# A routed feed-forward cut into three batches and one, with the first part routed inside attention

### Which function is being tuned?

```python
def ffn(h):                      # h: layer norm of x, (4096, 128)
    logits = h @ router_w        # 14 experts
    e = argmax(logits); p = softmax(logits)[e]
    hid = gelu(h @ w1[e] + b1[e])        # 128 -> 256, exact gelu
    return p * (hid @ w2[e] + b2[e])     # 256 -> 128
x = x + 0.5 * ffn(layernorm(x))
x = x + attention(layernorm(x))          # 16 heads of 8, L = 1024, rope, softmax
x = x + 0.5 * ffn(layernorm(x))
```

### Which lines change?

The second feed-forward is no longer a call of the general stage but a class of its own that runs in attention's block. Its tokens are cut into 24 tiles (three batches) and 8 (the last batch), with 37 and 21 blocks. The out projections, norms and logits of the first three batches are spread as extra turns over attention's groups 4 to 14; the first part is routed in group 14 and scattered during group 15. The expert weights are loaded into the places of the query and key stacks once these are read. The first part's blocks start behind attention, and the last batch's projection, norm and routing stand between them. In both feed-forwards the blocks are unrolled, the copied block weights hold the up weights alone (258 of 642 columns), and the down product and its bias read the resident weights at the block's expert, whose number TensorE now loads too. The diff, cut to its core:

```diff
 FC = F // P
 TILES = B * LT
 HT = TILES // 2
+SPLIT = (24, 8)
...
 WX = B2 + D
+SIZES = ((6, 6, 6, 5, 5, 5, 4), (4, 6, 6, 5))
+NB = [sum(sizes) for sizes in SIZES]
+HB_IN = (max(HB, NB[0]), max(HB, NB[1]))
...
     def blocks(eng, step):
-        for k in range(2 * RING):
-            step(k, k)
-        with eng.Fori(1, BLOCKS // (2 * RING)) as it:
...
+    def load_experts(engine, experts, pair, n):
+        _, experts[n:n + 4] = nc.values_load_multi_w_load_instructions(
+            m.block_e[0:1, 2 * RING * pair + n:2 * RING * pair + n + 4], engines=[engine], min_val=0, max_val=E - 1,
...
-            def down(k, i):
+            experts = [None] * (2 * RING)
+            def down(k, n):
+                i, e = n % RING, experts[n]
                 pe.wait_ge(gelu_done, k + 1)
                 if late(k, 2):
                     pe.wait_ge(y_kept, k - 1)
                 for c in range(FC):
-                    last = pe.matmul(yb[i], m.hid[:, i, c, :], m.wblk[:, i, W2 + c * D:W2 + (c + 1) * D],
+                    last = pe.matmul(yb[i], m.hid[:, i, c, :], m.wx[:, e, W2 + c * D:W2 + (c + 1) * D],
                                      start=(c == 0), stop=(c == FC - 1))
                 last.then_inc(y_done, 1)
...
-            for k in range(2 * RING):
-                step(k, k, 0)
-            with pe.Fori(1, BLOCKS // (2 * RING)) as it:
-                for i in range(2 * RING):
-                    step(it * 2 * RING + i, i, it)
+            pe.wait_ge(rt.r, 2 * rt.ROUTING)
+            for k in range(BLOCKS):
+                if k % 4 == 0:
+                    load_experts(mybir.EngineType.PE, experts, k // (2 * RING), k % (2 * RING))
+                step(k, k % (2 * RING), k // (2 * RING))
...
                     dve.wait_ge(y_kept, k - RING + 1)
-                dve.tensor_copy(m.wblk[:, n % RING, :], m.wx[:, experts[n], :]).then_inc(w_copied, 1)
+                dve.tensor_copy(m.wblk[:, n % RING, 0:W2], m.wx[:, experts[n], 0:W2]).then_inc(w_copied, 1)
                 if late(k, DOWN):
                     keep(k - DOWN, (n - DOWN) % (2 * RING), full if (n - DOWN) % RING == 0 else None)
...
-                        load_experts(it, n)
-                    step(it * 2 * RING + n, n, it * 16)
+            for k in range(BLOCKS):
+                pair, n = k // (2 * RING), k % (2 * RING)
+                if n % 4 == 0:
+                    load_experts(mybir.EngineType.DVE, experts, pair, n)
+                step(k, n, 16 * pair if pair else None)
             dve.wait_ge(rt.exped, 2)
...
+class LastFeedForward:
+    UP, DOWN = 2, 4
...
+    def load_weights(self, sp, exp_done):
+        m = self.m
+        sp.wait_ge(exp_done, GH * NC * LT * (NG * B - 2))
+        sp.dma_start(m.up_w[:, :, 0:F], self.w1.rearrange("e p f -> p e f")).then_inc(self.experts_loaded, 16)
+        sp.wait_ge(exp_done, GH * NC * LT * (NG * B - 1))
+        for c in range(FC):
+            sp.dma_start(m.down_w[:, :, c * D:(c + 1) * D], self.w2[:, c * P:(c + 1) * P, :].rearrange("e p d -> p e d"))\
+                .then_inc(self.experts_loaded, 16)
+        sp.dma_start(m.down_w[:, :, FC * D:], self.b2.unsqueeze(0).to_broadcast([P, E, D])).then_inc(self.experts_loaded, 16)
+        sp.wait_ge(self.rt.scattered[0], 16 * SPLIT[0])
+        self.load(sp, 0)
+        self.load(sp, 1)
...
+    def sync(self, sp):
+        m, small = self.m, len(SIZES[0])
+        for n in range(len(self.rounds)):
+            across = n < small <= n + 2
+            if n + 2 < len(self.rounds) and not across:
+                sp.wait_ge(self.block_turned, self.end(n))
+                self.load(sp, n + 2)
+            self.store(sp, n)
+            if across:
+                if n + 2 == small:
+                    sp.wait_ge(self.rt.scattered[1], 16 * SPLIT[1])
+                self.load(sp, n + 2)
+        for i in range(2):
...
+    def gpsimd(self, pool):
+        layer_norm_roots(pool, self.m, self.rt, B - 1)
+        for c in range(SPLIT[0] // 4, TILES // 4):
+            self.rt.scatter(pool, c)
+        rounds = 0
+        for h in range(2):
+            rounds += len(SIZES[h])
+            for i in range(2):
+                pool.wait_ge(self.round_stored[i], 16 * len(range(i, rounds, 2)))
+            for q in range(SPLIT[0] // 4) if h == 0 else range(SPLIT[0] // 4, TILES // 4):
+                self.gather(pool, q)
...
+    def tensor(self, nc, pe, exp_done):
+        m, rt = self.m, self.rt
+        experts = [None] * (2 * RING)
+        pe.wait_ge(exp_done, GH * NC * LT * NG * B)
+        for h in range(2):
+            for i in range(NB[h] + self.DOWN):
+                k = self.first(h) + i
+                if i < NB[h]:
+                    if i == 0:
+                        pe.wait_ge(rt.r, (h + 1) * rt.ROUTING)
+                    if i % 4 == 0:
+                        self.load_experts(nc, mybir.EngineType.PE, experts, h, i)
+                    n, at = self.where[k]
+                    if at == 0:
+                        pe.wait_ge(self.round_loaded[n % 2], 16 * (n // 2 + 1))
+                    if k >= 4:
+                        pe.wait_ge(self.gelu_done, k - 3)
+                    pe.transpose(self.own[k % 4][:, 0:P], m.xblk2[:, n % 2, at, :], m.ident[:, :]).then_inc(self.block_turned, 1)
+                if self.UP <= i < NB[h] + self.UP:
+                    self.up(pe, k - self.UP)
+                if i >= self.DOWN:
+                    self.down(pe, k - self.DOWN, experts[(k - self.DOWN) % len(experts)])
+                if h == 0:
+                    self.last_batch(pe, i)
...
+    def down(self, pe, k, e):
+        m, i = self.m, k % RING
+        pe.wait_ge(self.gelu_done, k + 1)
+        if k >= 2:
+            pe.wait_ge(self.y_kept, k - 1)
+        for c in range(FC):
+            last = pe.matmul(self.yb[k % 2], m.hid2[:, i, c, :], m.down_w[:, e, c * D:(c + 1) * D],
+                             start=(c == 0), stop=(c == FC - 1))
+        last.then_inc(self.y_done, 1)
+    def last_batch(self, pe, i):
+        m, rt = self.m, self.rt
+        if i == HEADS_AT:
+            pe.wait_ge(self.att_turn_free, self.att_turns)
+            for c in range(NC):
+                for t in range(4):
+                    last = pe.transpose(self.late[c][:, t * P:(t + 1) * P], m.attn[:, B - 1, 4 * c + t, :], m.ident[:, :])
+                last.then_inc(self.heads_turned, 1)
+        elif i == HEADS_AT + 2:
+            for c in range(NC):
+                pe.wait_ge(self.heads_kept, c + 1)
+                for t in range(4):
+                    last = pe.matmul(self.late[c][:, t * P:(t + 1) * P], m.pxnT[c][:, t * P:(t + 1) * P], m.wT[:, 3, :],
+                                     start=True, stop=True)
+                last.then_inc(self.out_done, 1)
+        elif i == XN_AT:
+            for c in range(NC):
+                q = NC * (B - 1) + c
+                pe.wait_ge(rt.xn_done, 4 * q + 4)
+                for t in range(4):
+                    last = pe.transpose(self.late[c][:, t * P:(t + 1) * P], m.rows[:, B - 1, 4 * c + t, :], m.ident[:, :])
+                last.then_inc(self.xn_turned, 1)
+        elif i == XN_AT + 2:
+            pe.wait_ge(self.xn_kept, NC)
+            for t in range(LT):
+                last = pe.matmul(rt.part_logits[1][:, t, :], m.fxnT[:, t // 4, t % 4 * P:(t % 4 + 1) * P], m.router[:, :],
+                                 start=True, stop=True)
+            last.then_inc(self.logits_done, 1)
+        elif i == CHOOSE_AT + 1:
+            rt.sum_choices(pe, 1)
...
+    def route_last(self, dve):
+        m, rt, b = self.m, self.rt, B - 1
+        for c in range(NC):
+            dve.wait_ge(self.out_done, c + 1)
+            xs = m.x[:, b, 4 * c:4 * c + 4, :]
+            dve.tensor_tensor(xs, self.late[c].rearrange("p (t d) -> p t d", d=D), xs, ALU.add).then_inc(self.out_added, 1)
+            dve.wait_ge(self.out_added, c + 1)
+            chunk_stats(dve, m, b, c, range(0, 2))
+            yield
+            chunk_stats(dve, m, b, c, range(2, 4))
+        layer_norm_step(dve, m, rt, b)
+        yield
+        yield
+        dve.wait_ge(rt.rstd_done, b + 1)
+        for i in range(LT):
+            normalise_tile(dve, m, b, i, m.rows[:, b, i, :], rt.xn_done)
+            if i == LT // 2 - 1:
+                yield
+        yield
+    def vector(self, nc, dve, pv_done):
+        m, rt = self.m, self.rt
+        experts = [None] * (2 * RING)
+        last = self.route_last(dve)
+        dve.wait_ge(self.experts_loaded, 16 * (2 + FC))
+        dve.wait_ge(self.biases_copied, 1)
+        dve.wait_ge(pv_done, LT * NG * B + 1)
+        for h in range(2):
+            for i in range(NB[h] + self.DOWN):
+                k = self.first(h) + i
+                if i < NB[h]:
+                    if i == 0:
+                        dve.wait_ge(rt.r, (h + 1) * rt.ROUTING)
+                    if i % 4 == 0:
+                        self.load_experts(nc, mybir.EngineType.DVE, experts, h, i)
```

(179 more changed lines are left out.)

393 lines of the change are left out of this document (249 added, 144 removed).

### What did one profiled run look like?

How to read it: one execution, slowest core, us unless ns; L and a number is a source line. 1 busy time by engine, 2 the same in 40 slices (tenths; PEclk the granted TensorE clock), 3 DMA queues, 4 the chain that set the end, 5 groups by cost and what they waited for, 6 DMA issues and landing times. The chain is left out here.

```text
span 1096.3 us, 16515 instructions
## 1 busy us (share of the span) xinstructions
PE 966.1 (88%) x5702; PEld 443.2 (40%) x5702; DVE 884.6 (81%) x1836; ACT 681.5 (62%) x1507; POOL 211.1 (19%) x274
## 2 busy tenths in 40 slices
PE   4479578799999999999999999999999998965980
PEld 3379544113333333333333333333333334444980
DVE  5657679899989989899899898989989984555772
ACT  1168437206777777777777777777777775733860
POOL 2662377400000000000000000000000000137255
PEclk9999878658999999999999999999999999986995
DMA  9944316912102012021020220201202000054544
GB/s 300 236 142 136 90 39 217 277 54 45 46 1 45 14 33 46 1 46 40 7 46 2 45 46 1 46 18 29 45 1 46 2 1 4 1 145 131 156 139 115
DMA packets 96780, 77.63 MB, mean 71 GB/s; under 512 B 14505, under 2 KB 79045, under 8 KB 96709
## 3 DMA queue, kind: packets, MB, share of 16 engines
q1 hardware_dynamic: 92613, 68.32, 23.6%
q0 software_dynamic: 4096, 8.40, 2.6%
HBM read 43.96 MB, written 31.06 MB: 68 GB/s over the span
## 5 line engine op out<-in xcount | busy, mean ns | idle before, releaser
L1107 DVE TENSOR_REDUCE half_maxima<-turn 128x1 f32<-128x512 f32 x1024 | 626.6, 681 | 65.2 <-PE turn L1066 65.2
L1232 ACT ACTIVATE shared<-scores 128x512 f32<-128x512 f32 x1004 | 512.1, 603 | 216.7 <-PE scores L1157 215.7
L1066 PE MATMUL turn<-k_stacks,q_stacks 96*128 96x512 bf16 x1024 | 389.2, 400 | 9.1 <-DMA k_stacks<-k_parts 6.9
L1157 PE MATMUL scores<-q_stacks,k_stacks 99*128 99x512 bf16 x1004 | 360.2, 381 | 2.3 <-ACT shared L1232 1.0
L1066 PEld LDWEIGHTS turn<-k_stacks,q_stacks 96*128 96x128 bf16 x1024 | 100.1, 98 | 252.6 <-DVE half_maxima L1107 154.8
L1157 PEld LDWEIGHTS scores<-q_stacks,k_stacks 99*128 99x128 bf16 x1004 | 97.8, 98 | 130.0 <-ACT shared L1232 72.3
L1171 PE MATMUL av<-shared,v_group 128*32 128x512 f32 x1024 | 123.1, 598 | 0.0
L1171 PE MATMUL av<-shared,rope_tables 128*32 128x512 f32 x1024 | 123.1, 598 | 0.0
L1334 POOL TENSOR_TENSOR maxima_negated<-zeros,maxima 128x32 f32<-128x32 f32 x16 | 4.0, 252 | 477.4 <-DVE maxima L1091 477.4
L380 POOL DMA_INDIRECT attn_tokens<-slots_out,slot_indices x64 | 64.3, 1005 | 74.6 <-DMA slots_out<-scratch 51.5
L263 POOL DMA_INDIRECT slots_in<-attn_tokens,slot_indices x64 | 64.8, 1013 | 66.1 <-DVE slot_indices L334 47.8
(11 more groups left out here) (154 smaller groups left out, 746.2 us busy)
## 6 DMA issues: line engine op xcount, KB each, us to landing
q_stacks<-q_parts SPq DMA_DIRECT2D x16, 576.0 KB
k_stacks<-k_parts SPq DMA_DIRECT2D x48, 192.0 KB
scratch<-slots_in SPq DMA_DIRECT2D x20, 384.0 KB, 3.6
slots_out<-scratch SPq DMA_DIRECT2D x20, 384.0 KB, 2.6
q_parts<-shared SPq DMA_DIRECT2D x18, 256.0 KB, 4.3
q_parts<-attn_tokens SPq DMA_DIRECT2D x18, 256.0 KB, 5.1
slots_in<-zeros SPq DMA_DIRECT2D x2, 1920.0 KB, 12.8
shared<-in_L_ffn_w_dram SPq DMA_DIRECT2D x2, 1792.0 KB, 13.9
```

The lines of the kernel that those rows point to most:

```text
L1066: last = pe.matmul(out, m.qs[0:SHIFT, uu, h, qt * P:(qt + 1) * P], m.ks[0:SHIFT, uu, h, c * HALF:(c + 1) * HALF], start=True, stop=True)
L1107: dve.tensor_reduce(m.half_maxima[:, uu % 2, j % NC, j // NC:j // NC + 1], src, AX.X, ALU.max)\
L1157: pe.matmul(bank[:, :], m.ks[0:KROWS, u, h, s * P:(s + 1) * P], m.qs[0:KROWS, u, h, c * HALF:(c + 1) * HALF], start=True, stop=True).then_ ...
L1232: act.activation(m.probs[:, s % 2, h, c * HALF:(c + 1) * HALF], bank[:, :], ACT.Exp, scale=SCALE).then_inc(exp_done, 1)
```

### How long did it take before?

| what | before |
|---|---|
| time, median of 3 runs | 1097.16 us (1095.57 to 1099.37) |
| the profiled execution: its own time | 1098.07 us |
| its span | 1096.3 us |
| TensorE busy | 966.1 us (88%) |
| VectorE busy | 884.6 us (81%) |
| ScalarE busy | 681.5 us (62%) |
| GpSimd busy | 211.1 us (19%) |
| mean granted TensorE clock | 0.934 |

### What was predicted before the run?

The end behind attention was taken as a three-piece chain: first block near 970 us, first part to 1025, last gathers 1069, output near 1076. With 5 us for first feed-forward loads and its unnumbered dropped loop: 1079 us, range 1058 to 1102.

### What happened to the run time?

Change in run time: -0.98%.

The median went from 1099.25 us (9 runs, 1095.12 to 1102.26) to 1086.39 us (9 runs, 1084.08 to 1091.78): ratio 0.9902, 95% interval 0.9876 to 0.9928, so about 1% faster. The profiled execution took 1085.66 us, its span 1083.9 us.

What follows compares the result with a forecast made beforehand.

Steps and rivals of the forecast that it cites:

- Attention ends near 967 us: In attention: extra projections, norms and logits cost TensorE about 3.6 us per chunk, six chunks; attention gains little, ending near 967.
- The first block starts near 970 us: Behind attention: 24 scatters at 1.26 us run through the last group, so the first block starts 33 us earlier.
- The first part's blocks take 55 us: Second feed-forward: 37 blocks at 1.05 us, 7 us last-batch products, 3 us waits, 0.3 us loads per four blocks; 1025.
- The first feed-forward pays 5 us for those loads: First feed-forward, equally bound by TensorE: loading expert numbers costs some 5 us.
- the dropped loop: First feed-forward: its loop is dropped; the prediction gave no size for this.
- GpSimd's gathers outlast the second part's blocks: At the end: 24 gathers, 30 us, outlast 21 blocks (to 1052); last 8 gathers end near 1069, output near 1076.
- The strongest way to the other side: Both feed-forwards: expert loads and register addresses make each block cost 1.5 us, some 50 us in all; ends near 1115.

### Why the prediction had the direction right and the size too large

The forecast was 1079 us, some 18 us less; measured were 1086.39 us and 13 us less. **The main cause of the gain** is the one forecast: the stretch in which the kernel waited for the last batch's routing and 16 scatters is gone. Between ScalarE's last copy of an attention output and the first block there lay 33.0 us, and now 2.0. **The main cause of its smallness** is that two pieces gave most of it back. Attention's groups grew by 27.6 us for turns whose removal from the last two groups saves only 17.7. And the end hangs on one queue of 32 gathers: from the store that releases them to the end it takes 50.4 us, where 16 gathers took 30.0, while the blocks ahead of that store save only 10.4. The queue was forecast; attention's growth is where the forecast missed.

The bullets below use one word of their own. Each of attention's 16 groups has eight *places*, 5.44 us long in most cases without extra work: TensorE forms eight score products, eight products for the row maxima and one product with the values, and VectorE reduces the eight maxima.

- *Attention ends near 967 us.* This step failed. Its last normalisation moved from 971.8 to 980.5 us. The prediction priced the extra turns by TensorE's products alone, 3.6 us a chunk of four tiles and 22 us in all, and had no term for VectorE's statistics and normalising, which go into groups where VectorE was busy for 35.91 of 40 us. Measured were 27.6 us. With VectorE's own turns left out, the kernel took 1075.04 us, 11 us less, and attention's groups were 11.5 us shorter. That leaves 16.1 us for the turns in which TensorE multiplies and VectorE copies or adds, less than the 22 forecast; with three quarters of their TensorE products left out, the kernel took 1080.9 us, 5.5 us less, and the twelve turns with transposed heads or norms still cost 0.51 us each. VectorE's idle time in a place of 5.44 us is one wait of about 0.5 us for the first product behind the value product, and 0.49 + 4.88 us of reductions already make 5.37. Two normalised tiles took 0.51 us of VectorE and cost 0.43, the norm's seven steps 0.92 and 0.84, two tiles' statistics 0.39 and 0.30: each its own time less 0.08 or 0.09. The copy of transposed heads or norms, 0.60 us for a cost of 0.51, fits the same rule, which would make these twelve turns VectorE's too (6.1 us), but no run leaves the copies out. With one tile in a place instead of two it was 0.18 us for half of 0.51, and the time could not be told from the changed kernel's (1085.89 us).
- *What the last two groups save.* The prediction gave no term for it; an end near 967 needs 27 us with 22 us of extra turns. Measured were 17.7: the extra turns are gone from there, and the last group's places take 4.23 us each.
- *The first block starts near 970 us.* It starts at 981.05. The chain was as forecast, 24 scatters 1.26 us apart, a landing of 2.2 and a load of 3.8 us, and the load lands 0.6 us behind TensorE's last product of attention. The start moved with attention, as the scatters wait for the routing in its last groups: they began at 945.6 us, and at 935.6 in the kernel without VectorE's own turns, where attention ended 10 us earlier.
- *The first part's blocks take 55 us.* They took 52.4 up to the last store. The 0.3 us for each TensorE load of four expert numbers does not show: blocks stand 1.00 us apart in stretches without other work, before and after.
- *The first feed-forward pays 5 us for those loads.* No such cost shows: attention's first output came at 299.3 us, against 300.6 before. A gain is not shown either, as the four other kernels, with the same code up to there, had 299.3 to 303.7 us. This term also leaves the sum open: the chain of the forecast ends near 1076, with 5 us more at 1081, and the step down to 1079 is the dropped loop, which has no number.
- *GpSimd's gathers outlast the second part's blocks.* Right in mechanism: 32 gathers 1.25 us apart. Forecast were 40 us, measured 42.5 (1035.92 to 1078.4), with one gather that took 3.63 us in place of 0.95. With 12 of them left out the kernel took 1082.99 us, and GpSimd waited for the second part instead. The end then came 5.5 us behind the last gather, where 7.5 were forecast.
- *The strongest way to the other side*, blocks of 1.5 us through expert loads and register addresses, did not come about: 1.00 us a block. Its 50 us, added to 1079, would give 1129 and not the 1115 that it names.

In the Trainium skill, the page Perfetto Trace Analysis, section Identifying the Most-Contended Engine, takes occupancy as a fair measure of how close VectorE is to its roofline. Here VectorE's occupancy was 90% in the groups before the change (35.91 of 40 us), and only 0.08 us of a place of 5.44, under 2%, could be filled. Read as a measure of room, the percentage does not agree with this, and the measurement decides.

### What carries over to other kernels?

Where two engines pass work to and fro through a few banks, idle time of the second one need not be room: add what it waits for in each turn to what it does, and compare that sum with the turn's length (here 0.49 + 4.88 us against 5.44). Work of VectorE that was moved into this loop cost its full time less 0.08 us a place, so such a move pays only if the stretch that it empties was longer. When a stage is split unevenly to start it earlier, look at what must follow the large part in one queue: here 24 gathers of 1.25 us replaced blocks as what sets the end.

### What did the runs show of the hardware?

In all five traces of the changed kernel and its four variants one gather is slow, 2.84 to 5.28 us in place of 0.95, and it ends 0.82 us behind a burst of VectorE additions of two SBUF operands. The changed kernel, VectorE, GpSimd and then SyncE, which issues the output's five stores, the first at 1063.51:

```profile
1061.02 5.34 DVE L994 SCALAR_TENSOR_TENSOR x_tokens<-attn_tokens,half_probability,x_tokens 128x128 f32<-128x128 f32 x20
```

```profile
1062.26 0.98 POOL L770 DMA_INDIRECT attn_tokens<-slots_out,slot_indices  x1 [0.30 <-issue]
1063.55 3.63 POOL L770 DMA_INDIRECT attn_tokens<-slots_out,slot_indices  x1 [0.30 <-issue]
1067.48 0.94 POOL L770 DMA_INDIRECT attn_tokens<-slots_out,slot_indices  x1 [0.31 <-issue]
```

```profile
1063.51 18.03 SPq L756 DMA_DIRECT2D out_dram<-x_tokens  x5
```

The burst ends at 1066.36, the gather at 1067.18. With 12 gathers left out it is 1064.27 and 1065.09, for a gather of 5.28 us. Gathers that started 0.8 to 2.1 us into a burst ran at their usual 0.94 to 1.04 us in four of the traces. There is a second candidate: the first store of the output, issued at 1063.51 us here, falls between 1.05 us before and 0.35 us after the start of the slow gather in all five traces, and those undisturbed gathers all started ahead of it. But a later store as large, issued at 1071.19 us just behind a shorter burst, left the gather at 1071.22 at 0.94 us. No run takes the burst or the store away, so which of them is the cause, or whether it takes both, is not shown. The slow gather lies on the chain and costs 2.7 us of the profiled execution's time. The Trainium skill, SBUF — State Buffer, section Who interferes with whom, says that a VectorE instruction with two SBUF inputs contends with a GpSimd instruction that reads SBUF, and the loser waits. The common 0.82 us agree with that, the gathers that ran undisturbed within the same burst don't.
